# A four-layer attention and feed-forward model on one core: the chunk loops of the feed-forward stages written out, and attention 1's four query groups made in four different steps of a pair

### Which function is being tuned?

```python
x = x + L0_xattn(layernorm(x), ctx);  x = x + L0_ffn(layernorm(x))
x = x + L1_xattn(layernorm(x), ctx);  x = x + L1_ffn(layernorm(x))
x = x + L2_xattn(layernorm(x), ctx, mask);  x = x + L2_ffn(layernorm(x))
x = x + L3_xattn(layernorm(x), ctx, ctx);  x = x + L3_ffn(layernorm(x))

# L1_xattn: 32 batches, 56 rows, 16 heads of 64
q, k, v = (x @ Wq), (context @ Wk), (context @ Wv)          # split into heads
attn = softmax(q @ k.T * 64 ** -0.5)
out = (attn @ v) @ Wo + bo

# L0_ffn and L2_ffn, for each expert with its routing weight w_e
y = w_e * ((silu(x @ W1.T) * (x @ W2.T)) @ W3.T)            # summed over experts

# L1_ffn: four times, with top-2 weights comb over 4 experts
h = gelu((layernorm(x) * g_e + b_e) @ w1_e + b1_e)          # 128 -> 512
x = sum_e comb_e * (x + h @ w2_e + b2_e)
```

### What does the change do?

Attention 1 asks for one query group in each of steps 1, 5, 7 and 12, each ahead of the step's transposes; two waits are moved to match (the projection waits for three groups of the next pair instead of four, and the wait for the projection's copy-out stands ahead of the fourth group). In the feed-forward stages every `Fori` over chunks becomes a Python loop, so that each chunk is written out with constants.

```diff
-    ask_at, tail = {1: (0, 1), 5: (2,), 7: (3,)}, 4
+    ask_at, tail = {1: 0, 5: 1, 7: 2, 12: 3}, 4
...
                 if up(n):
                     pe.wait_ge(q_kept, n)
-                if q == 0 and up(i - 2):
-                    pe.wait_ge(out_kept, i - 2)
+                if q == nq - 1 and up(i - 1):
+                    pe.wait_ge(out_kept, i - 1)
...
-                pe.wait_ge(q_kept, nq * (min(i + 3, NP + 1) if isinstance(i, int) else i + 3))
+                pe.wait_ge(q_kept, min(nq * (i + 3) - 1, nq * (NP + 1)))
...
                     project(i - 1, 1 - b)
-                asks = ask_at.get(u, ()) if live(i, u, 0) else ()
-                for q in asks[:1]:
-                    queries(i + 1, q)
+                if live(i, u, 0) and u in ask_at:
+                    queries(i + 1, ask_at[u])
                 if live(i, u, 1):
                     turn(*((i, u - 1) if u > 0 else (i - 1, nu - 1)))
-                for q in asks[1:]:
-                    queries(i + 1, q)
...
                     denominator(i, u)
-                    for q in ask_at.get(u, ()):
-                        queries(i + 1, 1 - b, q)
+                    if u in ask_at:
+                        queries(i + 1, 1 - b, ask_at[u])
...
                 chunk(0, True)
-                with pe.Fori(1, NC) as c:
+                for c in range(1, NC):
                     chunk(c, False)
...
-                with pool.Fori(0, NC) as c:
+                for c in range(0, NC):
                     for k in range(packs):
...
-            with dve.Fori(1, NC - 1) as c:
+            for c in range(1, NC - 1):
                 chunk(c, False)
```

More of the change, by code:

```diff
@@ L2148, in _ @@
                 chunk(0, True)
-                with act.Fori(1, NC) as c:
+                for c in range(1, NC):
                     chunk(c, False)
@@ L2181, in _ @@
                 chunk(0, True)
-                with dve.Fori(1, NC) as c:
+                for c in range(1, NC):
                     chunk(c, False)
```

### What does the profiler show before the change?

One profiled execution on the slowest core, in us unless ns is written; L12 is line 12 of the kernel. 1 busy time (PEld: TensorE's weight loads), 2 busy tenths in 40 slices (PEclk: granted clock), 3 DMA queues, 4 the chain that ended last, 5 costly groups with the idle time before them and its releaser, 6 DMA issues. The chain is left out here.

```text
span 4795.5 us, 94443 instructions
## 1 busy us (share of the span) xinstructions
PE 4123.8 (86%) x31863; PEld 3434.8 (72%) x31863; DVE 3356.7 (70%) x6433; ACT 2557.1 (53%) x5650; POOL 2123.3 (44%) x2167
## 2 busy tenths in 40 slices
PE   5399999993789999999999888776999999959684
PEld 4277777773589989899898766554777777747573
DVE  4477777775567777777777688876777777745545
ACT  0056666662256666666566466663566666634341
POOL 0122222221277777777777476665122222214320
PEclk6599999996789999999999988887899999979786
DMA  7345454540101001101011000000545454400371
GB/s 248 106 106 112 103 114 101 115 88 10 30 25 30 25 25 30 30 25 30 25 30 30 19 18 18 18 1 21 113 104 114 103 115 101 109 27 0 98 183 38
DMA packets 102657, 316.15 MB, mean 66 GB/s; under 512 B 36390, under 2 KB 44888, under 8 KB 102424
## 3 DMA queue, kind: packets, MB, share of 16 engines
q1 hardware_dynamic: 98840, 294.71, 26.2%
q10 hardware_dynamic: 3584, 18.43, 1.0%
HBM read 146.07 MB, written 19.54 MB: 35 GB/s over the span
## 5 line engine op out<-in xcount | busy, mean ns | idle before, releaser
L999 POOL TENSOR_TENSOR a1m_prob<-a1m_prob,a1m_den 128x500 f32<-128x500 f32 x672 | 666.2, 1018 | 327.7 <-DVE a1m_den L1157 327.7
L1183 ACT ACTIVATE a1m_prob<-a1m_ps_s,a1m_neg_max 128x500 f32<-128x500 f32 x672 | 446.8, 674 | 518.8 <-DVE a1m_neg_max L1136 518.8
L1133 DVE TENSOR_REDUCE a1m_bank_max<-a1m_ps_s 128x1 f32<-128x500 f32 x672 | 451.9, 678 | 237.8 <-PE a1m_ps_s L1047 237.2
L715 DVE TENSOR_REDUCE a2m_bank_max<-a2m_ps_s 112x1 f32<-112x500 f32 x768 | 489.3, 669 | 151.6 <-PE a2m_ps_s L579 146.9
L715 DVE TENSOR_REDUCE a0m_bank_max<-a0m_ps_s 112x1 f32<-112x500 f32 x768 | 489.2, 669 | 150.3 <-PE a0m_ps_s L579 145.9
L1080 PE MATMUL a1m_ps_o<-a1m_prob_t,a1m_cn 125*96 125x256 f32 (+1 forms) x3456 | 502.6, 299 | 0.4 <-DVE a1m_prob_t L1145 0.4
L1080 PEld LDWEIGHTS a1m_ps_o<-a1m_prob_t,a1m_cn 125*96 125x96 f32 x3456 | 467.6, 161 | 32.9 <-issue 0.6
L798 ACT ACTIVATE a0m_prob_t<-a0m_ring 125x448 f32<-125x448 f32 x768 | 391.3, 545 | 97.0 <-PE a0m_ring L533 93.3
L798 ACT ACTIVATE a2m_prob_t<-a2m_ring 125x448 f32<-125x448 f32 x768 | 391.3, 545 | 94.3 <-PE a2m_ring L533 91.4
L1047 PE MATMUL a1m_ps_s<-a1m_cxt,a1m_qhi 96*128 96x500 f32 x1344 | 436.3, 406 | 4.2 <-POOL a1m_cxt L977 2.4
L1145 DVE TENSOR_TENSOR a1m_prob_t<-a1m_ps_t,a1m_prob_t 125x512 fp32r<-125x512 f32 x672 | 420.3, 681 | 1.5 <-ACT a1m_prob_t L1194 1.4
(11 more groups left out here) (771 smaller groups left out, 9098.7 us busy)
## 6 DMA issues: line engine op xcount, KB each, us to landing
a0m_ks<-a0m_k_hi SPq DMA_DIRECT2D x256, 187.5 KB
a2m_ks<-a2m_k_hi SPq DMA_DIRECT2D x256, 187.5 KB
a0m_ks<-a0m_k_lo SPq DMA_DIRECT2D x128, 187.5 KB
a2m_ks<-a2m_k_lo SPq DMA_DIRECT2D x128, 187.5 KB
ctx_t<-cprep_tr ACTq DMA_DIRECT2D x32, 562.5 KB
a0m_raw<-ctx_t SPq DMA_DIRECT2D x32, 562.5 KB
a1m_cxt<-ctx_t SPq DMA_DIRECT2D x32, 562.5 KB
a2m_raw<-ctx_t SPq DMA_DIRECT2D x32, 562.5 KB
```

What stands on the lines that cost most here:

```text
L715: dve.tensor_reduce(bank_max[:, h % 2, u, c:c + 1], ps_s[0:ur, c, 0:BK], AX.X, ALU.max).then_inc(maxed, 1)
L999: pool.tensor_tensor(prob[:, s, at], prob[:, s, at], den[:, s:s + 1].broadcast_to([P, BK]), ALU.mult).then_inc(divided, 1)
L1133: dve.tensor_reduce(bank_max[:, s, k:k + 1], ps_s[:, k, 0:BK], AX.X, ALU.max).then_inc(bank_maxed, 1)
L1183: act.activation(prob[:, s, k * BK:(k + 1) * BK], ps_s[:, k, 0:BK], ACT.Exp, bias=neg_max[:, s:s + 1], accum_out=bank_den[:, s, k:k + 1]). ...
```

### What were the times without the change?

| | |
|---|---|
| median of 3 runs | 4797.4 us (4791.95 to 4810.49) |
| the profiled execution | 4797.21 us, its span from first to last instruction 4795.5 us |
| busy share of the span | PE 86%, DVE 70%, ACT 53%, POOL 44% |
| attention 1, from 1311.0 us | 1413.7 us, PE busy 1367.53 us of it |
| the four expert layers | 101.4, 101.7, 101.4 and 102.0 us |
| layer 2's gated stage | 161.3 us, PE busy 157.78 us |
| layer 0's gated stage | 68.1 us, PE busy 64.52 us |

### What was expected?

The prediction took PE to bound each touched stage. From 4797.2 us, -23.0 for attention 1, 0 for the gated stages and -1.4 for the expert layers gave 4772.8 us, range 4765 to 4786.

### Faster or slower?

Run time went down by 0.52%.

The changed kernel takes 4774.0 us in the median of 7 runs (4764.22 to 4783.78), the kernel before 4797.4 us beside it (7 runs, 4786.71 to 4810.49). The ratio is 0.9948, interval [0.9931, 0.9965]: 0.5% faster, 23.4 us, where 24.4 us were forecast. The profiled execution took 4781.63 us.

A forecast was written before the change was run, and what follows sets the result against it.

The forecast's parts named there:

- Step 1: In attention 1, loses its second query group and PE's wait for it: 5.58 us instead of 7.71, 2.13 less.
- Step 12: In attention 1, gains the fourth query group: PE pays 0.69 us a pair, 5.56 to 6.25 us.
- step 13: The step behind step 12 in attention 1, claimed to stay at 5.56 us without a new wait.
- The cover: DVE's idle time for PE's scores, 1.1 us in most steps, plus 0.69 us of step growth, hides the fourth group's copy.
- The moved waits: In attention 1, the projection's wait for query groups and the fourth group's wait for the projection's copy-out: cost nothing.
- The term of attention 1: -1.44 us a pair, 16 times: -23.0 us; the first pair may differ by a microsecond.
- The gated stages: Chunk loops written out: worth 0, 2.42 us a pack throughout, stages within 0.3 us of now.
- The expert layers: Loops written out: -1.4 us over four layers, 1.0 from ACT's early gelus; each layer 0 to 0.6 us shorter.
- Rival 1: In attention 1, PE's wait moves to step 13, each pair giving back 0.7 us: 4784 us; chance 0.10.
- rival 2: More gain in the expert layers, PE's waits for POOL going, 8.0 us instead of 1.4: 4766 us; chance 0.09.
- rival 3: In the chunk loops, each taken back edge costs an instruction fetch, 14 us more gain: 4758 us; chance 0.02.
- rival 4: Written-out straight code starves PE, with 10 more instruction packets to fetch: 4797 us and above; chance 0.05.

The follow-up runs named there:

- The two groups of step 12: The changed kernel with the third query group moved into step 12 beside the fourth: step 12 took 7.70 us, a pair 86.00 us.
- the loops alone: The kernel before with only the chunk loops written out, query groups asked as before: 4800.4 us against 4798.4, ratio 1.0001 [0.9991, 1.0011].

### Why was the prediction right?

**Step 1** was forecast at 5.58 us and takes 5.56, with the stall on the low part in its place; 2.14 us a pair were gained against 2.13. The two groups of step 12 show that the second group and its wait make this price in another step too.

**Step 12** was forecast at 6.25 and takes 6.24, step 13 at 5.56 and takes 5.57. The cover that the prediction named is what carries it: with the group one step later the cover is gone and 0.7 us a pair appear (6.96 - 5.56 - 0.69), 0.47 of it plain stall, and with a second group in the same step DVE is late in the next. The slack ahead of the next pair's step 0 is 4.95 us, where the prediction had some 5.6.

**The moved waits** cost nothing (step 8 takes 6.90 us after 6.93). Where the fourth group stands at the projection, its wait costs 0.82 us a pair (8.41 - 6.90 - 0.69), 0.54 of it plain stall. The last group on which the projection waits stands in step 7, one step ahead of it, in both kernels.

**The term of attention 1** was 16 x 1.44 = 23.0 us and measured 22.0: 15 pairs give 1.45 each, 21.7 us, and the first pair gave nothing (89.61 and 89.62 us). The prediction allowed it a microsecond. It can move by more: over the six kernels with this attention, attention 1 took 1388.4 to 1391.7 us, so the 22.0 of these two profiles could as well have been 25.

**The gated stages** were forecast at 0 and keep 2.42 us a pack, 14.52 and 38.72 us a looped chunk. That the whole stages stay within 0.3 us was wrong for layer 2's (0.7 us longer): the difference is in chunk 0, 41.27 us against 40.41 to the start of chunk 1, which was written out in both kernels. The attention edit alone, whose loops are those of before, has 164.9 us in this stage, and over all kernels it ran from 161.0 to 164.9.

**The expert layers** were forecast at -1.4 us. Chunks 1 and 2 lost 0.25 us and chunk 3 0.06 (26.81 to 26.75 from its first up-product to the layer's last matmul), 0.31 a layer, 1.2 us in four. The mechanism that the prediction named, ACT's register instruction, was priced at 1.0; the 0.4 on top came from no mechanism, and that PE's back edges (0.08 us a layer) go some way to fill it is luck. That each layer gets 0 to 0.6 us shorter was wrong: the third is 0.4 us longer and the fourth 0.9 shorter, through chunk 0 (24.12 to 24.91 and 24.64 to 24.09 us), which was written out in both kernels.

Sum: -22.0 - 1.2 = -23.2 us, where the medians differ by 23.4. That the two meet to 0.2 us is luck, since the interval of the ratio goes from 16.8 to 33.1 us. The step times carry the account. The prediction held 24 us for about what a measurement can tell from none and a gain above it for likelier than one below; the measured gain lies just below that line, and the interval lies on both sides of it but clear of zero.

**Rival 1** is excluded by step 13 (5.57 us), **rivals 2, 3 and 4** by the loops alone. Of rival 4's arithmetic the packets of q8 came as worked out, 144 instead of 134 on the whole page, and none was waited for. The argument against it was too strong in one figure: by the earlier trace rows attention 1 issues 13.0 matmuls and weight loads a microsecond and an expert layer 7.9, which is 1.6 times and not three.

### What carries over to other kernels?

A hand-written order is read step by step: a step that is longer than its neighbours with the same work names its wait, and the work goes to a step in which the next engine has idle time and the reader of the result comes late. When that wait is gone, look at once for what sets the step next; here it was another engine, and a reordering of that engine into its own gap was worth a further 9 us, but only up to the gap's size. A hardware loop costs what its register and branch instructions put on the bounding engine's path: here some 0.04 us at a back edge of PE and 0.05 to 0.08 us a pass on ACT in the expert layers, and nothing in the gated stages. That queued matmuls hide it there is argued, not shown.

### What did the runs show of the hardware?

Stages that begin behind a pause of PE show different clocks in runs of the same code. The first pair of attention 1 in the changed kernel and in the kernel with ACT's loop kept, whose attention is word for word the same, then the pair behind it, in windows of 90 and 85 us (columns as in the earlier trace rows):

```profile
1327.80:1417.80 90.00, 81.78 (x478) 72.35 (x479) 60.91 (x128) 49.38 (x126) 64.67 (x66) 0.87 0.10 27
1417.80:1502.80 85.00, 84.11 (x576) 77.67 (x575) 64.50 (x134) 52.96 (x134) 65.88 (x67) 1.00 0.10 28
```

```profile
1313.20:1403.20 90.00, 83.29 (x497) 74.42 (x498) 63.33 (x133) 50.65 (x128) 67.60 (x69) 0.89 0.10 27
```

In the 12 us before the pair PE had been busy for 5.6 and 5.8 us. The granted clock is 0.87 in the one and 0.89 in the other, and the first pair takes 89.62 and 86.73 us; over the kernels with this attention it ran from 86.59 to 89.62. The clock goes the same way, but 0.02 of 90 us is 1.8 us and the pairs differ by 2.9: what makes the rest is not shown. Layer 0's gated stage does the same: from 6 to 12 us behind its start, in the changed kernel and in that with the loops alone, whose code of this stage is the same:

```profile
1206.10:1212.10 6.00, 6.00 (x15) 3.84 (x14) 2.09 (x4) 2.01 (x4) 2.26 (x2) 0.50 0.00 0
```

```profile
1200.30:1206.30 6.00, 6.00 (x26) 4.50 (x26) 3.64 (x6) 2.28 (x5) 3.46 (x3) 1.00 0.00 0
```

PE is busy throughout in both, at 1.2 GHz in the one (15 matmuls) and at 2.4 in the other (26). In the 20 us before the stage PE had been busy for 6.71 and 7.25 us. The stage takes 68.2 and 63.8 us: PE works at 1.2 GHz for some 13 us in the one and 4.5 in the other, and half of the 8.7 us between them is the difference. Which of the two a run gets is not settled by these runs. It is 4 us here, and attention 0, the same code in all kernels, ran from 899.5 to 911.2 us. So a change of 1 us is read from the steps of a trace here and not from the times, which lie up to 24 us apart for one kernel.
